# SBUF start addresses of an attention and mixture-of-experts kernel, moved to multiples of 256 bytes

### What is the reference?

```python
xn = layernorm(x)                                   # x: (16, 512, 256) fp32
q, k, v = xn @ Wq, xn @ Wk, xn @ Wv                 # 16 heads of 64
wei = softmax(where(causal, q @ k.T * 64 ** -0.5, -inf))
attended = (wei @ v).reshape(16, 512, 1024) @ Wo + bo

scores = sigmoid(xn @ gate_w + gate_b)              # (.., 16)
values, indices = top_k(scores, 2)
values = values / sum(values)
mlp = lambda x, wg, wu, wd: (silu(x @ wg) * (x @ wu)) @ wd      # hidden width 128
routed = sum(values[n] * mlp(xn, *experts[indices[n]]) for n in range(2))
return x + attended + (xn + mlp(xn, *shared) + routed)
```

### What does the change do?

Three things move start addresses; no instruction, shape or transfer is added or taken away. FLEX_AT is rounded down to a multiple of 256 bytes, from 196576 to 196352. The small columns of the softmax (bias, total, inverse) are allocated behind the second stage's large buffers instead of in front of base. The index column weight_row, 79 words, is allocated first of all, followed by a filler up to the next multiple of 256, instead of standing in front of xnt and probs.

```diff
+LINE = 256
-FLEX_AT = 229344 - 32 * 1024
+FLEX_AT = (229344 - 32 * 1024) // LINE * LINE
...
         out_t = [[sb(f"out_t{r}{hl}", [P, GROUP, T], F32R) for hl in range(HALVES)] for r in range(2)]
-        bias = sb("bias", [P, QT, 2])
-        total = {31: sb("total31", [P, 4]), 20: sb("total20", [P, 4])}
-        inverse = {31: sb("inverse31", [P, 4]), 20: sb("inverse20", [P, 4])}
         base = [sb(f"base{r}", [P, QT, D]) for r in range(2)]
         normal = sb("normal", [P, QT, D], F32R)
         bo = sb("bo", [P, D])
         hid = sb("hid", [P, T])
         hs = sb("hs", [P, HALVES, T], F32R)
+        bias = sb("bias", [P, QT, 2])
+        total = {31: sb("total31", [P, 4]), 20: sb("total20", [P, 4])}
+        inverse = {31: sb("inverse31", [P, 4]), 20: sb("inverse20", [P, 4])}
...
+        weight_row = sb("weight_row", [P, SLOT_TILES], I32)
+        past = (nc.sbuf_base + 31) // 32 * 32 % LINE
+        if past:
+            sb("to_line", [P, (LINE - past) // 4])
         keep = {
             "ident_r": sb("ident_r", [P, P], F32R),
             "mask": sb("mask", [P, T]),
...
             "slot": [sb(f"slot{n}", [P, TT], I32) for n in range(2)],
-            "weight_row": sb("weight_row", [P, SLOT_TILES], I32),
+            "weight_row": weight_row,
         }
         keep["xnt"] = [sb(f"d_xnt{r}", [P, HALVES, KD, T], F32R) for r in range(2)]
```

### Where does the old version spend its time?

How to read it: one execution, slowest core, us unless ns; L and a number is a source line. 1 busy time by engine, 2 the same in 40 slices (tenths; PEclk the granted TensorE clock), 3 DMA queues, 4 the chain that set the end, 5 groups by cost and what they waited for, 6 DMA issues and landing times.

```text
span 1890.5 us, 53361 instructions
## 1 busy us (share of the span) xinstructions
PE 1844.1 (98%) x20422; PEld 1675.4 (89%) x20422; DVE 1399.4 (74%) x4092; ACT 1228.5 (65%) x3354; POOL 1003.3 (53%) x1506
## 2 busy tenths in 40 slices
PE   5899999999999999999999999999999999999998
PEld 2489899999999998999999999999999999998987
DVE  7688887777777776666766776676676788788886
ACT  4566666666676666666666666666666666666664
POOL 0144437786767763343343333433442767776774
PEclk9999999999999999999999999999999999999999
DMA  9645302434343422445455445446443132323222
GB/s 262 217 169 187 133 23 69 148 101 149 116 143 111 148 72 96 140 158 184 146 163 177 153 153 195 147 147 194 155 145 105 57 114 87 107 89 102 88 75 65
DMA packets 158603, 249.91 MB, mean 132 GB/s; under 512 B 27280, under 2 KB 112528, under 8 KB 158352
## 3 DMA queue, kind: packets, MB, share of 16 engines
q1 hardware_dynamic: 134688, 150.79, 24.2%
q0 software_dynamic: 23664, 95.70, 15.8%
HBM read 151.54 MB, written 94.90 MB: 130 GB/s over the span
## 4 chain that ended last, share of the span: by engine, by line
PE 93%; DMA 1%; DVE 0%; ACT 0%; POOL 0%; issue 0%; SPq 0%; POOLq 0%; DVEq 0%
PE d_bank L696 19%; PE d_bank L748 15%; PE d_bank L734 13%; PE d_bank L723 12%; PE d_bank L709 9%; PE d_bank L764 9%; PE d_bank L822 6%; PE d_bank L809 3%; PE d_bank L780 2%; PE d_bank L832 2%; DMA d_x<-queued_rows 1%; PE d_bank L769 1%; PE d_bank L791 1%; POOL d_probs L1351 0%; ACT d_probs L893 0%
## 5 line engine op out<-in xcount | busy, mean ns | idle before, releaser
L1351 POOL TENSOR_SCALAR d_probs<-d_probs,d_inverse 128x512 f32<-128x512 f32 (+3 forms) x1024 | 551.2, 553 | 689.6 <-DVE d_inverse L1028 689.3
L893 ACT ACTIVATE d_probs<-d_probs,d_bias 128x512 f32<-128x512 f32 (+3 forms) x1024 | 562.7, 552 | 154.2 <-DVE d_bias L1022 154.2
L1022 DVE CUSTOM_DVE_ANT_0 d_probs<-d_bank,mask 128x512 f32<-128x512 f32 (+3 forms) x1024 | 430.0, 485 | 1.5 <-PE d_bank L734 1.4
L696 PE MATMUL d_bank<-d_xnt,wqk_all 128*128 128x512 f32 x1536 | 404.4, 399 | 0.6 <-PEq L146 0.6
L696 PEld LDWEIGHTS d_bank<-d_xnt,wqk_all 128*128 128x128 f32 x1536 | 271.1, 188 | 51.2 <-issue 0.7
L748 PE MATMUL d_bank<-d_probs_t,d_v 128*64 128x128 f32 x5120 | 307.8, 275 | 0.1
L748 PEld LDWEIGHTS d_bank<-d_probs_t,d_v 128*64 128x64 f32 x5120 | 276.9, 137 | 16.8 <-issue 5.0
L734 PE MATMUL d_bank<-d_ks,d_qs 64*128 64x512 f32 (+3 forms) x3072 | 273.3, 323 | 4.7 <-issue 3.0
L734 PEld LDWEIGHTS d_bank<-d_ks,d_qs 64*128 64x128 f32 x3072 | 241.0, 186 | 21.0 <-issue 4.5
L723 PEld LDWEIGHTS d_bank<-ident_r,d_probs_moved 64*128 64x128 f32 x5120 | 221.0, 135 | 26.0 <-issue 26.0
L723 PE MATMUL d_bank<-ident_r,d_probs_moved 64*128 64x64 f32 x5120 | 235.4, 245 | 3.6 <-POOL d_probs L1351 3.5
(11 more groups left out here) (126 smaller groups left out, 2162.9 us busy)
## 6 DMA issues: line engine op xcount, KB each, us to landing
queued_rows<-d_zeros SPq DMA_DIRECT2D x79, 256.0 KB, 2.4
d_x<-queued_rows SPq DMA_DIRECT2D x79, 256.0 KB, 3.9
routed_rows<-d_y SPq DMA_DIRECT2D x79, 256.0 KB, 2.8
expert_rows<-d_w SPq DMA_DIRECT2D x32, 384.0 KB, 3.1
a_x_in<-in_L_attn_x SPq DMA_DIRECT2D x16, 512.0 KB, 8.3
xn_rows<-a_xn SPq DMA_DIRECT2D x16, 512.0 KB, 4.9
d_normal<-xn_rows SPq DMA_DIRECT2D x32, 256.0 KB, 3.3
d_base<-in_L_attn_x SPq DMA_DIRECT2D x32, 256.0 KB
```

What stands on the lines that cost most here:

```text
L696: last = pe.matmul(to[:, :], wqk[:, n % PAIRS, "qk".index(kind), wa, k, :], xnt[n // PAIRS % 2][:, xb, k, :], start=first, stop=(k == KD - ...
L893: act.activation(part, part, ACT.Exp, bias=bias[:, i, h:h + 1], scale=-1.0, accum_out=total[which][:, at % 4:at % 4 + 1]).then_inc(exp_don ...
L1022: dve.tensor_tensor_reduce(out=probs[:, i, h, 0:cols], in0=bank(f"s{fill}", u, h)[:, at * P:at * P + cols], in1=mask[:, T - cols:T], scale ...
L1351: pool.tensor_scalar(part, part, inverse[which][:, at % 4:at % 4 + 1], 1.0, ALU.mult, ALU.mult).then_inc(norm_done, 1)
```

### How long did it take before?

| | |
|---|---|
| median of 3 runs | 1891.32 us (1891.24 to 1891.97) |
| span of the profiled execution | 1890.5 us |
| TensorE matmuls busy | 1844.1 us, 98% of the span |
| TensorE weight loads busy (beside the matmuls) | 1675.4 us, 89% |
| VectorE busy | 1399.4 us, 74% |
| ScalarE busy | 1228.5 us, 65% |
| GpSimd busy | 1003.3 us, 53% |
| share of TensorE in the chain that ended last | 93% |
| DMA | 249.91 MB, mean 132 GB/s |

### What was expected?

The prediction took TensorE to bound the kernel where the change acts. It summed 1891.3 us before, minus 0 for TensorE's matmuls, minus 1 for waits on loads, to 1890.3 us, between 1883 and 1895.

### What happened to the run time?

Slower: a run takes 0.82% more time than it did.

The changed kernel takes 1908.3 us (1906.05 to 1909.63, 4 runs) against 1891.64 us (1891.24 to 1892.07, 4 runs) before. The medians are 16.7 us apart; the ratio of the runs is 1.0082, with a 95% interval from 1.007 to 1.0095.

A forecast was written before the change was run, and what follows sets the result against it.

The forecast's parts named there:

- likeliest case: Whole kernel: time within 0.2% of before, chance 0.66, against 0.24 for faster and 0.10 for slower.
- TensorE bounds the kernel: Where the change acts: TensorE busy 1844.1 of 1890.5 us, 93% of the span by the chain of waits.
- TensorE pays nothing for a start: TensorE's 256-column matmuls: wo and experts' groups agree at 133 ns, wv 129 ns, so 0 us booked.
- a possible gain of 4.1 us: Experts' matmuls: 4 ns above the value projection, over 948 matmuls, 4.1 us at most.
- the first stage and the loads give back 1 us: TensorE's waits, 26.7 us in the first stage and 4.6 us for d_x: sooner loads save perhaps 1 us.
- a slower end would come through GpSimd and the transposes: GpSimd's d_probs normalisation late for transposes, 3.5 us in 3 waits; twice as much again gives 1898 us; slower 0.10.

### Why was the prediction wrong?

The prediction was 1890.3 us with a range of 1883 to 1895, and its likeliest case was no change. Measured were 1908.3 us against 1891.64, a ratio of 1.0082 (1.007 to 1.0095).

**The main cause.** A matmul has a stationary operand, which a weight load brings in, and a moving one. The change made these two start at the same remainder of 256 in the projections and the transposes of the probabilities, and all but the 512-column ones of queries and keys run slower for it. These groups hold about half of TensorE's 20422 matmuls. Before, the weights and the identity stood 128 past a multiple of 256 and the activations (xnt, probs, out_t) 192 past, a distance of 64; afterwards all stood at 0. The value projection went from 198.1 to 205.3 us, the output projection from 204.7 to 209.4, the transposes of the probabilities from 235.4 to 237.8, queries and keys from 404.4 to 406.8 (a rise that is not shown to come from the addresses: they took 405.0 us in a run with the same shared remainder and 404.9 in one with a distance of 64, neither with the slow stretch told of below). With the activations of the old kernel moved until they shared the weights' remainder of 128, and no weight touched, it took 1908.57 us, a ratio of 1.0074 (1.0053 to 1.0095). With the activations of the changed kernel moved 64 bytes away from the weights' remainder it took 1891.9 us, a ratio of 0.9999 (0.9989 to 1.0009). Moved by 128 or by 256 bytes instead they left it slow, at 1905.47 and 1905.87 us. So whether the operands stand on a multiple of 256 made no difference that can be measured here; the distance between the two did.

**That TensorE bounds the kernel: right.** It was busy 98% of the span before and after, and 19.2 us more of busy time made the span 17.3 us longer. This is also why a few nanoseconds a matmul count.

**That TensorE pays nothing for a start: the step that failed.** The prediction booked 0 us for TensorE; its matmuls took 19.2 us more. It compared three groups of 256-column matmuls, 129 ns for the value projection, 133 for the output projection and 133 for the experts, and took each operand by its own start. It also took the weights to stand on a multiple of 256, without looking at where the allocator begins: the weights stood 128 past, the activations 192 and the buffers behind the softmax columns 96, where it has 0, 64 and 224. What counts is the distance: 64 in the first two groups, 0 in the third. The 4 ns by which the experts' matmuls stood above the value projection were booked as a possible gain of 4.1 us (4.2 by the experts' own row). They were the price of a shared remainder, which those matmuls paid already and the others were about to pay: in the changed kernel, with the experts' weights (and their x and y) moved 64 bytes away from their activations, these matmuls fell from 133.5 to 128.2 ns, 5.1 us in all, and the kernel took 1898.91 us. The value projection rose from 129.0 to 133.7 ns, 4.7 ns over 1536 matmuls; in that run with the experts' weights moved, whose trace lacks the slow stretch, it took 133.0. The output projection misled: at a distance of 64 it took 133.3 ns already, as much as the experts' group at a distance of 0, and rose to 136.3. Groups of different structure do not share a base, so their equality did not show that the start is free.

**That the first stage and the loads give back 1 us: not borne out, and small.** The first stage's waits for the normalised x fell from 26.7 to 25.4 us, but those for d_x (the experts' rows as they are loaded) rose from 4.6 to 5.6, 0.3 us less in all. The loads of d_x landed in a median of 3.1 us instead of 3.9, but with only the flexible region and the softmax columns moved, and the same target address, they took 3.8, so the alignment of their target is not the reason.

**That a slower end would come through GpSimd and the transposes: wrong.** The transposes' wait for GpSimd's normalised probabilities was 3.5 us before and after. The slower end came through TensorE's own pace, a way the prediction did not name.

**The part that is clock.** Behind the first wait for the experts' rows, between 758 and 775 us, the changed kernel lost 2.6 us, in a stretch whose granted clock is a mean of 0.83 from 750 to 770 us (part at 1.2, part at 2.4 GHz) where the kernel before has 1.00. The rest of the delay grew gradually: 6.6 us up to that stretch and 8.1 us behind it. The traces of all four kernels that took 1905 us or more have a slow stretch somewhere between 740 and 780 us, those of the four that took 1899 us or less have none there. What sets it off is open: in the changed kernel it followed a wait for d_x of 3.0 us, and the kernel before had a wait of 2.7 us there and no slow stretch, but in the changed kernel with the activations moved on by 128 bytes the longest such wait was 2.2 us, by 256 bytes 1.8 us, and a slow stretch came all the same.

**What is argued and not shown.** The traces show weight loads beside the matmuls, busy 89% of the span where the matmuls are busy 98%. That the reads of the moving operand and of the next stationary one get into each other's way when their starts agree is the natural reading, but no run took the weight load away or spread it in time. The Trainium skill, SBUF — State Buffer, section "Who interferes with whom", gives TensorE two independent read ports, one for the moving operand and one for the weight load, and says that only the port pair that VectorE shares with GpSimd causes contention. If that held for these reads whatever their addresses, the change would have cost nothing, 1891.6 us. The measured 1908.3 us and the two runs that put the loss in and took it out again by moving the activations and what lies behind them do not bear that out, and the measurement decides.

**What stays open.** With the flexible region and the softmax columns moved and everything else as before, the kernel took 1896.21 us, a ratio of 1.0021 (1.001 to 1.0032), though no operand of a projection had moved. The value and the output projection were 1.6 us longer each there. The value projection's excess lies wholly in the stretch in which the experts' tiles run, 131.5 ns a matmul against 128.4 between 780 and 1400 us, and 129.2 in both from 100 to 740 us. So about a quarter of the loss may have a second source. It is not the start of the flexible region by itself: with that region at the same address and the activations 64 bytes past the weights the value projection took 128.8 ns in that stretch, and the whole loss was gone.

### What carries over to other kernels?

Where TensorE is the bound, look at the start addresses of the two operands of a matmul as a pair, and keep their distance away from multiples of 128 bytes; here, in fp32r matmuls of 256 columns above all, a distance of 64 instead of 0 took the kernel from 1908.3 to 1891.9 us. A filler in front of one group of buffers was enough here, and rounding every large buffer to a multiple of 256 did the opposite. When two groups of matmuls of one shape differ by a few nanoseconds, ask what both operands' addresses have in common before booking the difference as noise or as a gain.

### What did the runs show of the hardware?

A 256-column fp32r matmul with 128 stationary columns, in the value projection, took 129.0 ns (198.1 us over 1536) at a distance of 64 bytes, 133.3 ns at 0 with both operands at 128 past a multiple of 256, 133.7 ns at 0 with both on one (133.0 where the trace has no slow stretch), 132.9 ns at 128 and 133.1 ns at 256. In the experts' matmuls it was 133.5 ns at 0 and 128.2 ns at 64. The 512-column matmuls of queries and keys pay nothing that can be told from the spread: 263.3 and 263.6 ns at 64 (404.4 and 404.9 us over 1536), and 263.7 at 0 in the run whose trace has no slow stretch in the middle (405.0 us). The 64-column transposes of the probabilities took 45.9 to 46.1 ns at a distance of 64 or 128 and 46.4 to 46.5 at 0 or 256. In these runs the price follows how far apart the two members of a pair start and not where the pair stands, but for the 3 ns whose source is open. Between the multiples of 128 it seems to be graded: the shared expert's down projection, 192 matmuls, took 33.4 us at 0, 33.0 and 33.2 with its operands 32 bytes off a multiple of 128 (before the change, and with the old kernel's activations moved by 192 bytes), and 32.2 and 32.5 at 64; no run was made for that alone.
